# A vision-transformer layer on eight cores: single full-precision attention products, bias tables from GpSimd, one fused VectorE pass

**Trace summary.** One profiled execution on the slowest core, in us unless ns is written; L12 is line 12 of the kernel. 1 busy time (PEld: TensorE's weight loads), 2 busy tenths in 40 slices (PEclk: granted clock), 3 DMA queues, 4 the chain that ended last, 5 costly groups with the idle time before them and its releaser, 6 DMA issues.

```text
span 548.2 us, 7981 instructions; the slowest of 8 cores (526.6 to 548.2 us)
## 1 busy us (share of the span) xinstructions
PE 474.7 (87%) x2578; PEld 381.7 (70%) x2578; DVE 408.3 (74%) x1028; ACT 270.6 (49%) x853; POOL 266.6 (49%) x291
## 2 busy tenths in 40 slices
PE   8794967977875999997989989979968799998997
PEld 6663856855764777785968767858857578775776
DVE  1549999999999997849599998494899981533122
ACT  0146655776573664464466765454646554121111
POOL 4223866565463453364483655363756267331121
PEclk9895978985585655596988995877979599986799
DMA  7950100000000000000000000000000000000000
GB/s 227 306 204 1 45 23 23 2 1 0 1 2 0 1 1 1 0 1 1 2 1 0 2 2 22 1 1 2 0 1 1 2 22 1 1 0 23 0 1 23
DMA packets 6638, 13.00 MB, mean 24 GB/s; under 512 B 1324, under 2 KB 3472, under 8 KB 6340
## 3 DMA queue, kind: packets, MB, share of 16 engines
q1 hardware_dynamic: 6596, 12.49, 7.5%
HBM read 11.28 MB, written 1.20 MB: 23 GB/s over the span
## 4 chain that ended last, share of the span: by engine, by line
DVE 46%; PE 45%; ACT 2%; issue 2%; SPq 2%; DMA 2%; POOL 1%; DVEq 0%; ACTq 0%
DVE probs L808 30%; PE bank L1035 15%; PE bank L1257 12%; DVE neg_max L816 4%; PE bank L1139 3%; PE bank L1121 3%; DVE xn L751 3%; PE bank L1234 3%; PE bank L1171 2%; DMA x<-in_x 2%; PE bank L1104 2%; PE bank L1049 1%; SPq L377 1%; DVE stats L727 1%; PE bank L1105 1%
## 5 line engine op out<-in xcount | busy, mean ns | idle before, releaser
L808 DVE SCALAR_TENSOR_TENSOR probs<-masks,v_raw,probs 98x140 f32<-98x140 uint8 (+2 forms) x576 | 247.0, 500 | 4.5 <-ACT probs L580 4.4
L490 POOL TENSOR_TENSOR probs_tl<-probs_t,probs_th 98x392 fp32r<-98x392 f32 x96 | 101.2, 1056 | 27.8 <-ACT probs_t L605 23.9
L486 POOL TENSOR_TENSOR probs_th<-probs_t,one 98x392 fp32r<-98x392 f32 x48 | 45.9, 957 | 138.1 <-ACT probs_t L605 138.1
L1257 PE MATMUL bank<-w_out,hid 128*98 128x192 f32 (+1 forms) x448 | 103.5, 388 | 0.0
L588 ACT ACTIVATE probs<-probs,neg_max 98x196 f32<-98x196 f32 x192 | 87.6, 470 | 22.9 <-DVE neg_max L816 22.9
L1257 PEld LDWEIGHTS bank<-w_out,hid 128*98 128x98 f32 (+1 forms) x448 | 83.8, 198 | 12.7 <-issue 9.5
L1035 PE MATMUL bank<-x2t,w_fc 128*128 128x392 f32 (+1 forms) x280 | 86.8, 428 | 0.0
L1121 PE MATMUL bank<-ident,probs 98*98 98x98 f32 x384 | 61.3, 292 | 10.3 <-ACT probs_t L605 7.5
L1139 PE MATMUL bank<-probs_th,v 98*128 98x196 f32 x192 | 58.7, 333 | 13.0 <-ACT o L613 13.0
L1035 PEld LDWEIGHTS bank<-x2t,w_fc 128*128 128x128 f32 (+1 forms) x280 | 55.0, 214 | 19.6 <-issue 19.1
L605 ACT COPY probs_t<-bank 98x392 f32<-98x392 f32 x96 | 47.6, 496 | 39.7 <-PE bank L1121 39.6
(11 more groups left out here) (109 smaller groups left out, 660.7 us busy)
## 6 DMA issues: line engine op xcount, KB each, us to landing
x<-in_x SPq DMA_DIRECT2D x16, 294.0 KB, 7.4
hid<-in_w_fc SPq DMA_DIRECT2D x1, 1792.0 KB, 13.6
w_out<-in_w_out SPq DMA_DIRECT2D x1, 1344.0 KB
out<-x SPq DMA_DIRECT2D x4, 294.0 KB
probs<-in_w_qk SPq DMA_DIRECT2D x1, 768.0 KB, 8.1
w_tok<-in_w_tok SPq DMA_DIRECT2D x1, 576.0 KB, 4.2
h<-in_selectors SPq DMA_DIRECT2D x2, 168.0 KB
w_proj<-in_w_proj SPq DMA_DIRECT2D x1, 288.0 KB
```

Source lines behind the costliest of these rows:

```text
L486: pool.tensor_tensor(probs_th[:, U % 2, jt, :], probs_t[:, jt, :], one[:].to_broadcast([HALF, PT]), ALU.mult).then_inc(probs_high_ready, 1)
L490: pool.tensor_tensor(probs_tl[:, U % 2, jt, :], probs_t[:, jt, :], plain(probs_th[:, U % 2, jt, :]), ALU.subtract).then_inc(probs_low_read ...
L808: nc.vector.scalar_tensor_tensor(out=sc[:, half, lo:hi], in0=masks[:, half, m, lo:hi], scalar=diff[:, 2 * img + half, at:at + 1], in1=sc[: ...
L1257: last = nc.tensor.matmul(bank[Y[b]][0:HALF, (t % 2) * C:(t % 2 + 1) * C], tile[:, t * HALF:(t + 1) * HALF], w_out[0:rows, j, :], start=Fa ...
```

**Old kernel.**

| what | before |
|---|---|
| time, median of 3 runs | 550.99 us (547.43 to 551.01) |
| profiled execution, slowest core's span | 548.2 us |
| TensorE busy | 474.7 us (87%), 2578 products |
| VectorE busy | 408.3 us (74%), 1028 instructions |
| ScalarE busy | 270.6 us (49%) |
| GpSimd busy | 266.6 us (49%) |
| score products, both parts (L1104, L1105) | 384 records, 30.8 + 26.6 us |
| value products, both parts (L1139) | 384 records, 58.7 + 54.9 us |
| gate products (L1234) | 48 records, 24.1 us |
| ScalarE: scores out (L580), high part of probabilities (L601) | 42.2 us, 23.9 us |
| GpSimd: low and high parts (L490, L486) | 101.2 us, 45.9 us |
| GpSimd: experts' gates and squares (L476, L472) | 33.9 us, 27.2 us |
| VectorE: relu times gate (L893) | 16 of 560 ns |
| chain that ended last | VectorE 46%, TensorE 45% |

**Computes.**

```python
h = patchify(x) @ W.T + b                      # 196 tokens of 192 channels, an image
n = layernorm(h)
q, k, v = split_heads(n @ qkv_w.T)             # 12 heads of 16; q scaled by 16 ** -0.5
lookup = q @ rpe_w                             # per head and query, one number a bucket
attn = q @ k.T + take_along_axis(lookup, bucket)   # bucket: 4 classes of token distance
h = h + (softmax(attn) @ v) @ proj_w.T + proj_b
n = layernorm(h)
scores = sigmoid(n @ router_w.T)               # 8 experts
idx = top_k(scores + balance_bias, 2)
tw = scores[idx] / (scores[idx].sum() + 1e-20)
mlp = lambda w1, w2: square(relu(n @ w1)) @ w2
out = h + mlp(shared) + sum_e combine[e] * mlp(expert e)   # all experts computed, 0 where not picked
```

**Change tried.** The kernel is rebuilt around half-steps of one head. Scores and values become one float32 product each, with weights of 32 rows or 32 columns, two heads side by side in different row or column strips of the array. GpSimd builds a table of the three near buckets for each unit in SBUF: twelve scaled masks and three adds. VectorE reads scores from PSUM and the table, adds, scales by minus 1/4, writes to SBUF and takes the row minimum, all in one pass for each half; ScalarE's exponential negates again. Query and key products are five of 128 columns instead of six. Three PSUM banks are handed round as a ring among all short products, in the order of the program. The gates reach all partitions by DMA instead of products with selectors; they are square roots, VectorE multiplies them onto the relu, and ScalarE squares.

```diff
-            def bias(U, e):
-                pair, img, hp = unit(U)
-                sc = probs[:, U % PROB_BUFS, e]
-                done = 2 * U + e
-                dve.wait_ge(scores_in, done + 1)
-                if hp == 0 and e == 0:
-                    dve.wait_ge(v_raw_in, 2 * pair + img + 1)
-                for i, m in enumerate((2, 1, 0)):
-                    for half in range(2):
-                        lo, hi = window(half, m)
-                        if i:
-                            dve.wait_ge(biased, 6 * done + 2 * i + half - 1)
-                        at = (2 * hp + e) * NEAR + m
-                        nc.vector.scalar_tensor_tensor(
-                            out=sc[:, half, lo:hi], in0=masks[:, half, m, lo:hi],
-                            scalar=diff[:, 2 * img + half, at:at + 1], in1=sc[:, half, lo:hi],
-                            op0=ALU.mult, op1=ALU.add).then_inc(biased, 1)
-            def row_max(U, e):
-                dve.wait_ge(biased, 12 * U + 6 * e + 6)
-                nc.vector.tensor_reduce(neg_max[:, U % PROB_BUFS, e, :], probs[:, U % PROB_BUFS, e], AX.X, ALU.max,
-                                        negate=True).then_inc(max_ready, 1)
...
+            def bias_and_max(N):
+                U, e = divmod(N, 2)
+                pair, img, u = unit(U)
+                n = head_of(U, e)
+                sc = SCORE[N % SCORE_BANKS]
+                dve.wait_ge(scores_ready, N + 1)
+                if u == 0 and e == 0:
+                    emptied(dve, "v", pair, img)
+                if e == 0:
+                    dve.wait_ge(bias_ready, U + 1)
+                if N >= PROB_BUFS:
+                    filled(dve, "pt", N - PROB_BUFS)
+                for half in range(2):
+                    cols = sc[0:HALF, half * TOKENS:(half + 1) * TOKENS]
+                    nc.vector.tensor_tensor_reduce(
+                        out=probs[:, N % PROB_BUFS, half, :], in0=cols, in1=bias_tile[:, U % TILE_BUFS, e, half, :], scale=-(HD ** -0.5), scalar=3.0e38,
+                        op0=ALU.add, op1=ALU.min, accum_out=low[:, N % PROB_BUFS, half:half + 1]).then_inc(max_ready, 1)
...
+            def bias_of(U):
+                pair, img, u = unit(U)
+                buf = U % TILE_BUFS
+                if u == 0:
+                    emptied(pool, "v", pair, img)
+                if U == 0:
+                    pool.wait_ge(masks_in, 16 * len(mask_loads))
+                if U >= TILE_BUFS:
+                    pool.wait_ge(max_ready, 4 * (U - TILE_BUFS) + 4)
+                for e in range(2):
+                    for half in range(2):
+                        lo, hi = window(half, 2)
+                        at = head_of(U, e) * NEAR + 2
+                        pool.tensor_scalar(bias_tile[:, buf, e, half, lo:hi], wide_masks[:, half, lo:hi],
+                                           diff[:, pair % 2, 2 * img + half, at:at + 1], None, ALU.mult)
+                if U:
+                    pool.wait_ge(bias_ready, U)
+                for e in range(2):
+                    for half in range(2):
+                        lo, hi = window(half, 1)
+                        at = head_of(U, e) * NEAR + 1
+                        last = pool.tensor_scalar(near_tile[:, e, half, :], near_masks[:, half, lo:hi],
+                                                  diff[:, pair % 2, 2 * img + half, at:at + 1], None, ALU.mult)
+                last.then_inc(near_ready, 1)
+                for e in range(2):
+                    for half in range(2):
+                        at = head_of(U, e) * NEAR
+                        last = pool.tensor_scalar(own_tile[:, e, half, :], ident[0:HALF, 0:HALF],
+                                                  diff[:, pair % 2, 2 * img + half, at:at + 1], None, ALU.mult)
+                last.then_inc(own_ready, 1)
+                pool.wait_ge(near_ready, U + 1)
+                for half in range(2):
+                    lo, hi = window(half, 1)
+                    cols = bias_tile[:, buf, :, half, lo:hi]
+                    last = pool.tensor_tensor(cols, cols, near_tile[:, :, half, :], ALU.add)
+                last.then_inc(near_added, 1)
+                pool.wait_ge(own_ready, U + 1)
+                pool.wait_ge(near_added, U + 1)
+                own_cols = bias_tile[:, buf].rearrange("q e i (b c) -> q e (i b) c", c=HALF)[:, :, 0::3, :]
+                pool.tensor_tensor(own_cols, own_cols, own_tile[:], ALU.add).then_inc(bias_ready, 1)
...
-            def low_probs(U, jt):
-                pool.wait_ge(probst_in, 2 * U + jt + 1)
-                if jt == 0 and U >= 2:
-                    pool.wait_ge(pv_done, U - 1)
-                if jt == 1:
-                    pool.tensor_tensor(probs_th[:, U % 2, jt, :], probs_t[:, jt, :],
-                                       one[:].to_broadcast([HALF, PT]), ALU.mult).then_inc(probs_high_ready, 1)
-                    pool.wait_ge(probs_high_ready, U + 1)
-                pool.tensor_tensor(probs_tl[:, U % 2, jt, :], probs_t[:, jt, :],
-                                   plain(probs_th[:, U % 2, jt, :]), ALU.subtract).then_inc(probs_low_ready, 1)
...
+            def gates(f):
+                emptied(sp, "gt", f)
+                if f:
+                    emptied(sp, "fc", f - 1, RT - 1)
+                else:
+                    sp.wait_ge(fc_low_ready, len(FC_LOW_AT))
+                for e in range(EXPERTS):
+                    tile, second = divmod(3 * e, 2)
+                    source = comb_t[e:e + 1, :]
+                    whole, part = (tile + 1, tile) if second else (tile, tile + 1)
+                    rows = slice(64, 128) if second else slice(0, 64)
+                    sp.dma_start(gate[:, whole, :], source.unsqueeze(1).to_broadcast([1, 128, PT])).then_inc(gate_in[whole], 16)
+                    sp.dma_start(gate[rows, part, :], source.unsqueeze(1).to_broadcast([1, 64, PT])).then_inc(gate_in[part], 16)
...
+            def square(f, i):
+                rows = LAST_ROWS if i == HT - 1 else 128
+                tile = hid[0:rows, i, :]
+                emptied(act, "fc", f, i)
+                nc.scalar.activation(tile, tile, ACT.Square).then_inc(hid_ready, 1)
...
+            def gated_tile(f, i):
+                filled(dve, "fc", f, i)
+                parts = 1 if i % 3 != 1 else 2
+                dve.wait_ge(gate_in[i], 16 * parts * (f + 1))
+                if f:
+                    dve.wait_ge(y_done[1], HT * (f - 1) + i + 3)
+                free(nc.vector.scalar_tensor_tensor(out=hid[:, i, :], in0=ring("fc", f, i)[:, 0:PT], scalar=0.0, in1=gate[:, i, :],
+                                                    op0=ALU.max, op1=ALU.mult), "fc", f, i)
...
-            def scores(U, e):
...
-                    at = bank[SCORE[e]][0:HALF, half * TOKENS:(half + 1) * TOKENS]
-                    nc.tensor.matmul(at, queries[both, g, rows], k[both, 0, g, keys], start=True, stop=False)
-                    last = nc.tensor.matmul(at, queries[high_rows, g, rows], k[high_rows, 1, g, keys], start=False, stop=True)
...
+            def scores(U):
+                pair, img, u = unit(U)
+                if 2 * U + 2 > SCORE_BANKS:
+                    pe.wait_ge(max_ready, 2 * (2 * U + 2 - SCORE_BANKS))
+                if img == 0 and u == 0:
+                    emptied(pe, "qk", pair, 1)
+                if img == 0 and u == 1:
+                    emptied(pe, "qk", pair, 2)
+                if img == 0 and u == 4:
+                    emptied(pe, "qk", pair, 4)
+                buf, keys = pair % 2, slice(img * TOKENS, (img + 1) * TOKENS)
                 for half in range(2):
                     rows = slice(img * TOKENS + half * HALF, img * TOKENS + (half + 1) * HALF)
+                    for e in range(2):
+                        n = head_of(U, e)
+                        chunk, key_chunk = (n % 2, 0) if n < 8 else (2, 1)
+                        first = n // 2 * SLOT if n < 8 else n % 2 * 64 + (n - 8) // 2 * SLOT
+                        slot = slice(first, first + SLOT)
+                        last = nc.tensor.matmul(SCORE[(2 * U + e) % SCORE_BANKS][0:HALF, half * TOKENS:(half + 1) * TOKENS],
+                                                queries[slot, buf, chunk, rows], k[slot, buf, key_chunk, keys],
+                                                start=True, stop=True)
+                        if half:
+                            last.then_inc(scores_ready, 1)
...
-                terms = [(e, jt, part) for e in range(2) for jt in range(2) for part in (probs_th, probs_tl)]
...
+            def values(U):
...
+                if U % 2 == 0 and U >= 4:
+                    pe.wait_ge(o_in, U // 2 - 1)
+                for jt in range(2):
+                    for e in range(2):
+                        n, at = head_of(U, e), SLOT * out_tile(U, e)
+                        last = nc.tensor.matmul(OUT[at:at + SLOT, 0:TOKENS], v[:, 2 * img + jt, n * SLOT:(n + 1) * SLOT],
```

(178 more changed lines are left out.)

1256 lines of the change are left out of this document (449 added, 807 removed).

**Predicted.** TensorE was to set the end: 400 to 450 us busy, against 474.7 before, plus 35 to 60 us idle at start, chains and tail, gave 478 us, range 440 to 525. GpSimd's 378 us would near the pace.

**After the run.** The edit cost 37.8% of the run time.

| | before | after |
|---|---|---|
| time, median of 4 runs | 549.47 us (547.43 to 551.01) | 756.0 us (754.77 to 757.06) |
| ratio | | 1.378, 95% interval 1.371 to 1.386 |
| profiled span, slowest core | 548.2 us | 753.5 us |
| TensorE busy | 474.7 us | 451.1 us |
| VectorE busy | 408.3 us | 158.9 us |

Ratios leave out executions in which one die was slower at a lower granted clock, and so does the time of one kernel further down, given from 446.37 and 450.04 us without the other two, 452.43 and 468.82.

The account below looks back on a forecast made before the run.

Parts of the forecast that it names:

- gate products (24 us): TensorE's products that spread the gates in the kernel before; the forecast counted their 24 us as going away.
- 7.9 us a unit, 378 us in all: GpSimd's twelve scaling and three adding passes per unit, 48 units, priced at 198 ns plus 2.19 ns a column.
- near the pace without clearly setting it: GpSimd with 378 us of table work would come near the kernel's pace, while TensorE sets the end.
- the 40 us ahead and the 68 behind: Time before and after the 48 GpSimd units, added to the tables in the slower case of 570 us.
- its way to slower: GpSimd's scaling costs 600 ns a pass instead of 400 to 500: 9.6 us a unit, 570 us; slower had 0.07.
- that formula: GpSimd pass price from tensor rows (408 ns for 96 columns, 1056 for 392): 198 ns plus 2.19 ns a column.
- the forecast's two branches: TensorE's score and value products: 89 us each if nothing overlaps, about half if neighbouring heads in other strips overlap.

Follow-up runs that it names:

- one kernel further down: The changed kernel with gates spread by TensorE products and GpSimd's tables of bucket 2 alone: 448.2 us.

**Why the prediction was wrong.**

The prediction was 478 us, in a range of 440 to 525, with 0.07 for slower. The kernel took 756.0 us. The main cause is two costs of about 150 us each: transfers that copy the gates to all partitions, for which the sum had no term, and bias tables on GpSimd, which the forecast held to be off the path and priced too low. With the transfers away the kernel took 608.6 us, and with most of the tables' work away too 448.2 us.

**The gate transfers had no term.** The forecast named "gate products (24 us)" as a saving, and never priced what takes their place: 16 transfers a pair, each of which repeats one 1568-byte row of one partition into 128 or 64 partitions. They take 7.46 and 3.73 us, one behind the other, 90 us a pair. For the last pair all of it lies open: from 652 to 744 us the DMA engines are busy 84% of the time, TensorE 40 and VectorE 6 of 92 us. For the pairs before it the engines, which work in order, stand in front of the gated tiles, and the attention behind those tiles with them: VectorE's waits that end with these transfers by name are 129.7 us over all pairs, and 55.7 of them lie in the last one. With the gates spread by TensorE products and nothing else changed the kernel took 608.6 us: 147 us less. With the same transfers reading 128 and 64 partitions of another tile (the values are then no gates, and only the time counts) they landed 2.3 us after their issue instead of 22.3, and the kernel took 591.3 us. 200,704 bytes in 7.46 us are 26.9 GB/s, and 100,352 in 3.73 us are 26.9 too: that is the rate at which one partition's row was repeated here. Whether the single partition or the rereading of the same bytes sets it stays open by the runs alone.

By the Trainium skill (page "SBUF — State Buffer", section "Door 1: The DMA port swizzle (why `[64,N]` ≈ `[32,N]`)") the bandwidth of a transfer depends on how many of SBUF's 16 ports its partitions reach, and all 16 give about 436 GB/s; one port would then give 27 GB/s, an estimate from that page. The trace agrees, with 26.9 GB/s.

**GpSimd's tables were held to be off the path, and their scaling pass was mis-sized.** The forecast came to 7.9 us a unit, 378 us in all, "near the pace without clearly setting it". Its own numbers say otherwise: with the 40 us ahead and the 68 behind that it used for its way to slower, 378 us of tables make 486, above the 478 forecast and without any other work of GpSimd. The price was too low as well. It took two-input rows (408 ns for 96 columns, 1056 for 392) for one-input scalings; these took 539, 563 and 640 ns for 98, 112 and 140 columns where that formula gives 413, 443 and 505, so a unit took 9.06 us, 435 us in all. With the gates by TensorE products and the full tables GpSimd had 77% of the chain, and the 608 us of the span are 31 us ahead of the first table, 435 of tables, 44 of GpSimd's other work and gaps, and 98 behind the last. With 378 us of tables the same sum gives 551 us, an estimate: the price is 57 us of the miss, and the larger part is that the path was not followed through GpSimd. With the tables cut to bucket 2 alone as well (four passes a unit), 448.2 us were left: so buckets 0 and 1 in GpSimd's tables cost 160 us over the pace that TensorE then set, with 70% of the chain. The forecast's way to slower (9.6 us a unit, 570 us) was this mechanism, given 0.07. Without the transfers the kernel passed those 570 us even at 9.06 us a unit, as that sum had nothing for GpSimd's other work, and the last tables were followed by 98 us and not by 68.

Each cost hides a part of the other. Cutting the tables alone gave 634.8 us (121 less), taking the transfers away alone 608.6 (147 less), both 448.2: 308 less, where the two single steps add up to 268. While a pair waits for its transfers GpSimd waits too, and the other way round part of the transfers run beside the tables.

**What held.** VectorE left the path: from 408.3 to 158.9 us (near 200 forecast), the fused pass 357 ns (350 to 400 forecast) and 83 ns to read its accumulator. The single full-precision scores and values came out at the lower of the forecast's two branches, about half of 89 us each: without either cost, at clocks of 0.91 to 0.96, their 384 records each of 196 columns took 47.1 and 43.1 us, 123 and 112 ns a record, while an output record of 192 columns took 205 ns (91.7 us over 448). That neighbouring heads overlap is the reading of this; small operands alone don't do it, as a gate product of 8 rows with no neighbour took 483 ns for 392 columns (46.4 us over 96), 242 for 196.

By the Trainium skill (page "TensorE: Matmul & The Clock Gate", section "Part 3: Packing small matmuls — row/col tiling") products whose operands sit in different strips of 32 rows or 32 columns run in the array at the same time. The rows above agree, at 1.7 to 1.8 times for pairs of heads (205 ns over 123 and 112).

**What came out right by luck.** TensorE's busy time was forecast at 400 to 450 us and was 451.1, and 408.1 without either cost. The forecast's own terms don't give that range: 474.7 less 171.0 for the old scores and values, plus 89 for both at half, less 24 and about 7, are 362 us. The old products had run partly at the same time as others (all groups of TensorE add up to 606.5 us in the kernel before, against 474.7 busy, and to 461.3 against 408.1 without either cost), so they gave back less than their own times. The kernel without either cost ended 30 us below 478, with 46 us of gate products still on TensorE, so the forecast had the rest of the kernel too slow. Part of that is the clock: 231 ns for an output record was a price at a mean clock of 0.80, and at 0.93 it took 205 ns, 12 us over 448 records. The two costs, 308 us, are more than the whole miss of 278.

ScalarE was forecast near 250 us and was 205.6, which moved nothing.

**What to carry to other kernels.**

When a change moves work off an engine, price what replaces it before counting the saving, a transfer as much as an instruction; the broadcast out of one partition ran at 26.9 GB/s here, and the same bytes read from many partitions landed in 2.3 us instead of 22.3. On GpSimd, count passes as well as columns, and price an operation from a row of its own kind: with twelve scalings a unit the kernel took 608.6 us, with six multiplies of twice the width and the same tables 495.9. An engine that is forecast to come "near the pace" is a case of its own with a large chance: add up its whole path, what stands ahead and behind included, because every 1 us a unit in its estimate is 48 us of the kernel once it sets the pace.

**What the runs showed of the hardware that was not expected.**

- GpSimd's scaling by one number a partition has no advantage over a two-input multiply: 539 ns for 98 columns and 640 for 140 (by these, 2.4 ns a column and about 300 ns fixed), while the multiply with both operands repeated took 518 ns for 196 and 656 for 280 columns (1.6 ns a column, about 195 fixed), and the plain add 657 for 224 and 1015 for 392.
- A power of 0.5 over 98x32 elements took GpSimd 5.45 us, in the routing chain of every pair; over 98x4 elements a power of -0.5 took 1.04 us.
- The mean granted clock was 0.73 in the kernel after, 0.81 with the gates by products, 0.89 with the six wider passes as well, and 0.93 to 0.95 with both costs away, while TensorE was busy 60%, 74%, 85% and 92% of the span. The kernel before doesn't fit that order: 0.80 at 87% busy, and 0.69 in a stretch where TensorE was busy 112 of 118 us. Why isn't settled by these runs.
